# Attention with a causal mask: the triangle added by VectorE in PSUM, and the fifth row tile's scores 128 columns later

**Profiler page.** How to read it: one execution, slowest core, us unless ns; L and a number is a source line. 1 busy time by engine, 2 the same in 40 slices (tenths; PEclk the granted TensorE clock), 3 DMA queues, 4 the chain that set the end, 5 groups by cost and what they waited for, 6 DMA issues and landing times. The chain is left out here.

```text
span 2053.6 us, 39014 instructions
## 1 busy us (share of the span) xinstructions
PE 1711.2 (83%) x11082; PEld 1406.3 (68%) x11083; DVE 1313.5 (64%) x2894; ACT 1027.3 (50%) x2281; POOL 853.3 (42%) x929
## 2 busy tenths in 40 slices
PE   6689889989987548886299999999999999649883
PEld 4456656656645347775289889899988989648772
DVE  3588888888888463332656777677677767573334
ACT  4877777677674325553243433344343433235551
POOL 0687877877887227775100100010010000047772
PEclk9879889889876659998589999999999999759996
DMA  2335434434444121112200000000000000101115
GB/s 78 114 115 139 145 113 141 139 110 150 139 122 151 46 124 45 49 48 53 63 1 0 0 0 0 0 0 0 0 0 0 0 0 0 41 15 50 48 48 137
DMA packets 90064, 124.53 MB, mean 61 GB/s; under 512 B 12314, under 2 KB 45534, under 8 KB 89472
## 3 DMA queue, kind: packets, MB, share of 16 engines
q1 hardware_dynamic: 79904, 104.23, 16.9%
q0 software_dynamic: 9216, 17.85, 3.2%
q10 hardware_dynamic: 864, 1.51, 0.2%
HBM read 108.34 MB, written 16.25 MB: 61 GB/s over the span
## 5 line engine op out<-in xcount | busy, mean ns | idle before, releaser
L2009 ACT ACTIVATE attn_probs<-attn_ps_s,attn_neg_max 128x128 f32<-128x128 f32 (+7 forms) x258 | 190.7, 739 | 369.3 <-DVE attn_neg_max L2047 283.7
L511 POOL TENSOR_TENSOR taps_in<-mac_state,mac_c_all 128x512 f32<-128x512 f32 x256 | 326.1, 1275 | 71.5 <-DVE mac_state L941 61.4
L1932 PE MATMUL attn_ps_o<-attn_v,attn_pT 128*128 x2304 | 303.4, 277 | 1.9
L1932 PEld LDWEIGHTS attn_ps_o<-attn_v,attn_pT 128*128 128x128 f32 x2304 | 277.6, 192 | 7.5 <-issue 5.4
L1906 PE MATMUL attn_ps_s<-attn_xk,attn_y 128*128 (+1 forms) x1158 | 267.9, 358 | 1.1 <-ACT attn_probs L2009 1.1
L2047 DVE TENSOR_REDUCE attn_neg_max<-attn_ps_s 128x1 f32<-128x128 f32 (+7 forms) x258 | 194.1, 752 | 75.5 <-PE attn_ps_s L1908 74.1
L1856 POOL CAST attn_m<-attn_m_all 128x256 fp32r (+1 forms) x33 | 13.1, 400 | 546.4 <-PE attn_ps_p L1876 544.4
L1677 ACT ACTIVATE experts_hT<-experts_ps_h,experts_b 128x128 f32<-128x128 f32 x576 | 164.1, 368 | 103.4 <-PE experts_ps_h L1644 103.3
L1906 PEld LDWEIGHTS attn_ps_s<-attn_xk,attn_y 128*128 128x128 f32 x1158 | 195.5, 191 | 26.4 <-issue 1.3
L1150 PE MATMUL mac_bank<-ident,taps_in 128*128 128x128 f32 x1024 | 190.7, 325 | 14.9 <-POOL taps_in L511 14.9
L2084 DVE COPY attn_pT<-attn_ps_t 128x512 f32<-128x512 f32 (+3 forms) x384 | 198.3, 544 | 2.7
(11 more groups left out here) (253 smaller groups left out, 3051.2 us busy)
## 6 DMA issues: line engine op xcount, KB each, us to landing
mac_c_all<-c_rows SPq DMA_DIRECT2D x256, 256.0 KB, 3.3
mac_b_all<-c_rows SPq DMA_DIRECT2D x48, 256.0 KB, 3.6
combine_rows<-expert_rows SPq DMA_DIRECT2D x32, 256.0 KB, 4.9
w<-in_w SPq DMA_DIRECT2D x2, 2048.0 KB, 9.9
experts_xs<-token_rows,source POOLq DMA_INDIRECT x144, 2.5
expert_rows<-experts_ys,target POOLq DMA_INDIRECT x144, 2.3
x<-in_hidden SPq DMA_DIRECT2D x8, 256.0 KB, 5.7
token_rows<-mac_stage SPq DMA_DIRECT2D x8, 256.0 KB, 3.7
```

The costliest lines, as they stand in the source:

```text
L511: pool.tensor_tensor(read[:, i % READS, :], state[:, i % STATES, :], c_all[:, i % CSLOTS, :], ALU.mult)\
L1932: last = pe.matmul(ps_o[:, 0:D], pT[:, s % 2, j * P:(j + 1) * P], v[:, G % 2, j, (s // TB) * D:(s // TB + 1) * D], start=(j == 0), stop=(j ...
L2009: act.activation(probs[:, s % 2, 0:n], ps_s[:, s % 2, 0:n], ACT.Exp, bias=neg_max[:, s % 2:s % 2 + 1], accum_out=row_sum[:, s % 4:s % 4 + ...
```

**Old kernel.**

- median of 3 runs: 2055.46 us
- profiled execution: 2055.69 us
- its span: 2053.6 us
- TensorE busy over the span: 83%
- VectorE busy over the span: 64%
- ScalarE busy over the span: 50%
- VectorE in 1400 to 1600 us: 141.76 of 200 us
- scores' matmuls (L1906): 1158, 267.9 us busy
- triangle's matmuls (L1908) in 1250 to 1740 us: 175, mean 230 ns
- maxima (L2047): 258, mean 752 ns

**Reference program.**

```python
q, k, v = (qkv[:, :, 0], qkv[:, :, 1], qkv[:, :, 2])
q = q * scale_attn
sim = jnp.einsum('bihd,bjhd->bhij', q, k)
causal_mask = jnp.triu(jnp.ones((n, n), dtype=bool), k=1)
sim = jnp.where(causal_mask, neg, sim)
attn = jax.nn.softmax(sim, axis=-1)
out = jnp.einsum('bhij,bjhd->bihd', attn, v)
```

**Modification.** The triangle is no longer added by a matmul of an identity with a bf16 triangle, but by a `tensor_tensor` of VectorE on the diagonal block in PSUM, with a float32 triangle and a semaphore (`masked`) between it and the maximum. The scores of row tile 4 (the fifth) start at column 128 of their slot: their two groups of matmuls then have 384 and 256 columns; before they had 512 and 256, of which the last 128 weren't used.

```diff
-        ident16 = s_.sb("ident16", [P, P], BF16)
-        causal = s_.sb("causal", [P, P], BF16)
+        causal = s_.sb("causal", [P, P])
...
+        def offset(i):
+            return P if i == CH // P else 0
...
-                for lo in range(0, n, CH):
-
-                    hi = min(lo + CH, n)
-                    wide = max(hi, lo + 2 * P)
+                o = offset(i)
+                for lo in range(0, o + n, CH):
+
+                    hi = min(lo + CH, o + n)
+                    first = max(lo, o)
+                    wide = max(hi, first + 2 * P)
                     for k, (one, two) in enumerate(PASSES):
-                        pe.matmul(ps_s[:, i % 2, lo:wide], y[:, slot, one, i * P:(i + 1) * P],
-                                  xk[:, b % 2, two, lo:wide], start=(k == 0), stop=(hi < n and k == 2))
-                pe.matmul(ps_s[:, i % 2, i * P:n], ident16[:, :], causal[:, :], start=False, stop=True)\
-                    .then_inc(scores_ready, 1)
+                        last = pe.matmul(ps_s[:, i % 2, first:wide], y[:, slot, one, i * P:(i + 1) * P],
+                                         xk[:, b % 2, two, first - o:wide - o], start=(k == 0), stop=(k == 2))
+                last.then_inc(scores_ready, 1)
...
-                act.activation(probs[:, s % 2, 0:n], ps_s[:, s % 2, 0:n], ACT.Exp, bias=neg_max[:, s % 2:s % 2 + 1],
+                o = offset(i)
+                act.activation(probs[:, s % 2, 0:n], ps_s[:, s % 2, o:o + n], ACT.Exp, bias=neg_max[:, s % 2:s % 2 + 1],
...
-                dve.wait_ge(scores_ready, G * STEPS + s + 1)
-                dve.tensor_reduce(neg_max[:, s % 2:s % 2 + 1], ps_s[:, s % 2, 0:(s % TB + 1) * P], AX.X, ALU.max,
+                t = G * STEPS + s
+                o = offset(s % TB)
+                diagonal = ps_s[:, s % 2, o + (s % TB) * P:o + (s % TB + 1) * P]
+                dve.wait_ge(scores_ready, t + 1)
+                dve.tensor_tensor(diagonal, diagonal, causal[:, :], ALU.add).then_inc(masked, 1)
+                dve.wait_ge(masked, t + 1)
+                dve.tensor_reduce(neg_max[:, s % 2:s % 2 + 1], ps_s[:, s % 2, offset(s % TB):offset(s % TB) + (s % TB + 1) * P], AX.X, ALU.max,
                                   negate=True).then_inc(max_ready, 1)
```

More of the change, by code:

```diff
@@ L1812, in attention_phase @@
         scores_ready = s_.sem("scores_ready")
+        masked = s_.sem("masked")
         max_ready = s_.sem("max_ready")
@@ L1827, in _ @@
         def _(pool):
-            pool.memset(ident16[:, :], 0.0).then_inc(mask_steps, 1)
             pool.memset(causal[:, :], 0.0).then_inc(mask_steps, 1)
-            pool.wait_ge(mask_steps, 2)
-            pool.affine_select(out=ident16[:, :], in_=ident16[:, :], compare_op=ALU.not_equal, fill=1.0,
-                               base=0, pattern=[[-1, P]], channel_multiplier=1).then_inc(mask_steps, 1)
+            pool.wait_ge(mask_steps, 1)
             pool.affine_select(out=causal[:, :], in_=causal[:, :], compare_op=ALU.is_ge, fill=-1e30,
@@ L1952, in _ @@
             pe.wait_ge(x_staged, 1)
-            pe.wait_ge(mask_steps, 4)
             for c in range(2):
@@ L2068, in _ @@
                 rest_of_y(c, 0, 0)
+            dve.wait_ge(mask_steps, 2)
             for s in range(2):
```

**After the run.** Run time stayed within half a per cent, up by 0.19%.

The changed kernel takes 2058.78 us (median of 20 runs, 2056.58 to 2063.22), the kernel before 2055.18 us (20 runs, 2053.51 to 2056.92). The ratio is 1.0019 with a 95% interval of 1.0013 to 1.0025: slower by 3.6 us, small but clear of the noise.

A forecast was written before the change was run, and what follows sets the result against it. The prediction took TensorE to bound the attention; hiding all VectorE work would give 2034 us, but two adds on a chain cost 0.40 us a cycle against 0.39 given back, nearly zero, so 2054 us, range 2040 to 2064.

The forecast's parts named there:

- That TensorE sets the pace: In the attention, 1036 to 1753 us of the span, TensorE was said to set the time, busy 199.36 of 200 us.
- What it would save: TensorE in the attention: about 17 us from 256 triangle matmuls removed, 5 us from 32 shorter fifth tiles.
- the case in which all new work is hidden: If VectorE's new adds in the attention stayed hidden behind TensorE, the kernel would take 2034 us.
- The chain through the fourth and fifth tile: From the fourth tile's scores to the third tile's values, two new adds make 4.33 + 0.66 = 4.99 us, 0.40 more.
- the other six steps: The cycle's steps outside the chain were to give back 6 x 0.065 = 0.39 us, making the sum nearly zero.
- One cycle of eight row tiles takes 22.2 us, and there are 32 of them.: Attention loop: the length and count of cycles that the prediction used.
- VectorE's average room: In the attention VectorE has 58 of 200 us free; averaged over the stage, the new adds were said to fit.
- The one case in which the prediction had it slower: An add with handover of 0.45 us, not 0.33: the cycle grows by 0.25 us, kernel 2063 us; slower had chance 0.27.
- the 5 us of the prediction's term: Fifth row tile: three passes 128 columns shorter save 0.16 us, over 32 tiles 5 us.

**Why the prediction was right or wrong.**

**The main cause.** An iteration of the attention's loop (one sequence, one pair of heads; 16 in all) has two cycles of eight row tiles. The change takes on average about 0.065 us of TensorE's time from each of the 256 triangles and 0.16 us from each of 32 fifth tiles, and it gives all of that back in waits, since the new VectorE adds of three of the eight row tiles lie on paths for which TensorE must wait; so the kernel became 3.6 us slower (2055.18 to 2058.78 us) and not faster. This was shown by putting tiles back on the matmul. With the fourth and fifth tile's triangles back on TensorE, the kernel took 2044.02 us, against 2058.78 us for the whole change; with the third tile's as well, 2039.56 us. With the seventh and eighth tile's back instead, as many adds as in the first of these, it took 2064.65 us.

**That TensorE sets the pace: right. What it would save: too high.** TensorE was busy for 199.36 of 200 us. With no triangle on either engine the kernel took 2038.76 us beside 2053.26 us of the kernel before, run with it: 14.5 us saved, 11.7 to 17.9 by the interval, where the prediction had 21 us for the case in which all new work is hidden. That is less because the kernel before already has a wait at the border of each iteration, and part of what TensorE saves falls into it: with no triangle its weight loads stood idle there for 9.6 us in all, before for 5.4 us. The iteration fell by 1.03 us, 16.5 us over 16 of them, and with the 4.2 us of longer wait that is 20.7 us of TensorE's time, close to the 21. On average the removed matmul thus cost about what was read from the rows, the distance of 0.07 us from its start to the transposes' start, and not its own duration of 0.23 us. By place it differs: those of the seventh and eighth tile cost 0.08 us each, those of the fourth and fifth nothing that can be seen (a cycle of 21.72 us with them, 21.71 us with no triangle). The Trainium skill, "TensorE: Matmul & The Clock Gate", section "Back-to-back issue gap", gives 128 columns about 56 ns as an isolated gap and about 81 ns in a stream of weight loads and matmuls; the 0.07 us of this trace, at a granted clock of 1.00, lies between them.

**The chain through the fourth and fifth tile: right, with two small errors that cancel.** The prediction saw that two of the new adds lie on a chain that ends in the third tile's values. It put one new add at 0.33 us with its handover, and the chain from the fourth tile's scores to those values at 4.99 us. In the trace of after the add takes 0.29 us and the maximum starts 0.33 us after it. From the add's start (1513.80) to TensorE's weight load (1518.81) it is 5.01 us, and the scores were ready about 0.04 us earlier, so 5.05: the handover from the last add to TensorE is 0.11 us (1518.70 to 1518.81), not 0.06. The chain is thus 0.46 us longer than before, and yet a cycle inside an iteration took 22.31 us before and 22.31 us after, so the other six steps gave back 0.46 us and not 0.39. That they balance was foreseen; that they came out equal to a hundredth of a us is luck. TensorE's weight loads stand idle for 0.66 us there, about as much as a cycle saves (8 x 0.065 + 0.16 = 0.68 us).

**What failed: "One cycle of eight row tiles takes 22.2 us, and there are 32 of them."** The sum took one cycle from the middle of an iteration and multiplied it by 32. Every second cycle holds the border of the loop, where the order of the work is another: the eighth tile's values come last in the iteration, TensorE makes the third tile's scores only behind them, and VectorE then has the third tile's triangle and maximum and the copy for the next values to do, one after the other, with TensorE waiting. In the kernel before it was 1.72 us from VectorE's add of the eighth tile's values to the next values, with TensorE's weight loads idle for 0.36 us at its end, so the path had no slack at all, and the change made it 2.05 us. The cycle with the border went from 22.58 to 22.75 us. Missing was thus a term of up to 15 x 0.33 = 5 us (15 borders lie between 16 iterations), of which the savings elsewhere covered part. That this add costs nearly its full length was shown by taking it away: with the third tile's triangle back on TensorE beside the fourth's and fifth's, the cycle with the border fell by 0.31 us, and the path at the border was 1.72 us again. The row that showed it was there before the change: TensorE's weight loads waited at the values' line 15 times for 5.4 us in all. The prediction's text set only VectorE's average room and the one chain against the change.

**The sum over one iteration, from the two traces.** Weight loads for the values waited 0.36 us before (at the border) and 0.66 + 0.83 + 0.43 = 1.92 us after (the chain in the middle, the border, and the chain again after the border): 1.56 us more. The iteration grew by 0.16 us, so TensorE saved 1.40 us. This is near 2 x 0.68 = 1.36. Over the 14 iterations between the first and the last that is 14 x 0.16 = 2.3 us slower where the prediction had about zero. The first iteration was 0.32 us shorter than before, and the last, which has no border behind it, 0.22 us over its 16 adds into x (42.39 to 42.17), so the attention as a whole grew by 1.8 us.

**The predicted time.** 2054 us with 2040 to 2064 as range; measured 2058.78. The range holds it, but the direction, +3.6 us with an interval of +2.7 to +5.1, was not seen: the time named was slightly less than before. The one case in which the prediction had it slower, an add of 0.45 us with its handover, did not come: the add took 0.33 us.

**VectorE's average room said nothing.** It had 58 of 200 us free and the eight adds took 18. In the kernel with the seventh and eighth tile's triangles back on TensorE, VectorE was busy 151.59 of 200 us, no more than the 156.86 us with the fourth and fifth, and the kernel was 20 us slower.

**The offset.** Alone, with all triangles on TensorE, it gave 3.2 us (1.4 to 5.1; 0.23 us an iteration), not the 5 us of the prediction's term, and TensorE's weight loads waited 1.9 us longer at the borders (7.3 us for 5.4). Taken out of the changed kernel, it made no difference: 2058.28 us without and 2058.78 us with it, since three shorter passes ahead of a wait only make the wait longer: 30.4 us in all at the values' weight loads with the offset, 25.1 us without it.

**What stays open.** Only 1.8 of the 3.6 us lie in the attention. In the two profiled executions, from the last add into x to the end it was 295.11 us before and 296.54 us after, 1.4 us more, in stages that the change does not touch. There TensorE's granted clock came back from 0.50 (1.2 GHz) to 1.00 (2.4 GHz) at 79.9 us after that add before the change and at 82.9 us after it; the windows view of 1839 to 1843 us of the span, before and (second fence) after, has TensorE busy throughout in both, with 37 matmuls at 1.00 and with 21 at 0.50:

```profile
1839.00:1843.00 4.00, 4.00 (x37) 4.00 (x37) 1.74 (x6) 2.73 (x10) 2.27 (x3) 1.00 0.14 36
```

```profile
1839.00:1843.00 4.00, 4.00 (x21) 4.00 (x21) 0.55 (x2) 1.96 (x8) 3.09 (x4) 0.50 0.21 52
```

Work that runs 3.0 us longer at half the clock would lose about 1.5 us, an estimate near the 1.4 us. It is not shown: no run isolates it, there is one profile of each kernel, and with the adds alone, without the offset, the clock came back at 80.9 us and the stretch still took 297.29 us.

**What to carry to other kernels.**

Moving work from the engine that sets the pace to one with spare time pays piece by piece, not as a whole: check for each instance which wait lies behind it. Here five of eight adds were free and three cost all that the change won; the kernel with just those three left on TensorE took 2039.56 us, 0.7% less than before. The Trainium skill, "Perfetto Trace Analysis", section "Optimization Strategies", advises to work, when the matmul engine stands idle, on the engines that block its critical path. The waits in these traces lead to VectorE, and the runs narrow that down to three of its adds and not its load.

In a loop, read the border between two iterations as a stretch of its own, since the steps' neighbours change there. A wait that the pacing engine already has there shows a path without slack, which passes a lengthening on: here 0.31 of 0.33 us.

**What the runs showed of the hardware that was not expected.**

At the border TensorE's weight load came 0.38 us after the end of the copy that it needs, in both kernels (1535.30 to 1535.68 before, 1536.64 to 1537.02 after). In the wait in the middle of an iteration it came 0.11 us after the end of the add that released it (1518.70 to 1518.81). Both are weight loads of the same line for the values of a tile; what makes the difference of 0.27 us was not tried. In the kernel's text the wait for the copy is the first of three in front of these matmuls and the wait for the add the last, so at the border two more waits stand between the copy and the weight load; whether they take the 0.27 us is not shown.
